# One fused language-model layer on one core: the same steps in another periodic order and another last turn

## The chip, the cores and the metric

The program runs on 1 core of one Trainium2 chip. The metric is the time of one execution in device microseconds (us).

## The reference

2048 token ids (4 sequences of 512) go through three stages. (1) A row of the embedding table, plus a bias. (2) A layer norm and an RWKV-7 attention block with 4 heads of 64: six mixes of each token with the one before it, projections r, k, v, low-rank paths for decay, gate and rates, a recurrence over a 64 x 64 state in each head, a norm over each head, a gate, an output projection, added to the residual. (3) A layer norm and a mixture of 8 experts, each token going to its best one.

```python
def step(S, xs):
    r_, w_, k_, v_, a_, b_ = xs
    sa = jnp.einsum('bhij,bhj->bhi', S, a_)
    S = S * w_[:, :, None, :] + sa[..., None] * b_[:, :, None, :] + v_[..., None] * k_[:, :, None, :]
    y = jnp.einsum('bhij,bhj->bhi', S, r_)
...
h = h + attn(layernorm(h))
idx = jnp.argmax(gates, axis=1); scores = jnp.max(gates, axis=1)
h = h + (gelu(x @ W1[idx] + b1[idx]) @ W2[idx] + b2[idx]) * scores      # x = layernorm(h)
```

## The kernel before, in words

All data are 32-bit floats. The 2048 tokens are cut into 8 slabs of 256 (`CH` = 2 tiles of 128 tokens). The recurrence is done in chunks: inside a slab a triangular system is inverted by doubling, and a state (`state`) is carried from slab to slab. So slab i+1 needs the state of slab i, while everything else of slab i+1 can be done ahead.

Nothing is scheduled by a compiler: each engine has its own program, written as one function `emit(step, i)` for it, and all engines walk the same list of steps given by `turns()`. A step has a part on one or several engines; an engine without a part in it passes over it. On each engine the instructions run strictly in the order of the list, and between engines they wait on counting semaphores. `ORDER` is a list of 58 entries `step:ahead`; in turn t (from -3 to 6) the entry is done for slab t + ahead, if there is such a slab. `LAST` is a list written out in full, which follows turn 6: the rest of slab 7, the routing of tokens to experts, and the 23 tiles of 128 sorted tokens of the experts.

The steps, with the lines by which the profile names them:

- F (first norm and mixes, slab t+2 or t+3). F.stats: VectorE L624, L627, L631, then GpSimd L324. F.rstd: ScalarE L418, L420. F.xn: VectorE L635, ScalarE L424. F.xT: TensorE transposes L1036, ScalarE copies L428, L431. F.xx: VectorE L640, L641 and two of the six mixes (helper `mixed`, L613).
- P (projections and factors, slab t+1 or t+2). P.k, P.r (TensorE L1007), P.v (L1014), P.lv (L1062 to L1065), P.lwa (L1087, L1088): each also has one mix of L613 on VectorE and copies on ScalarE (L436 to L459). P.norm: L1117, ScalarE L492 to L496. P.vga: L1093, L1094, ScalarE L464 to L470, GpSimd L331, L333. P.wup: L1019. P.key: VectorE L658 to L665. P.cum: TensorE L1112. P.decay: ScalarE L487, L488. P.lg: L1101. P.bP, P.ar, P.kP: VectorE L680, L670, L676. R.e: L1072, VectorE L793 to L798. P.Mb and P.Mk: TensorE L1151, and P.nb (L690) and P.mk (L706) take their results out on VectorE. P.t0: L696 to L702, which starts the doubling. P.tokk, P.tokb: TensorE L1026, ScalarE L504, L507. P.g: L1019, ScalarE L482, GpSimd L336. P.vc: VectorE L684, L686, GpSimd L340. P.q: GpSimd L344, L346, L349.
- Q (the doubling, then the state). Q.X0, Q.T0, Q.X1, ... Q.T4 are a chain: a product on TensorE (X: L1163, L1177, L1191, L1205, L1218; T: L1170, L1184, L1198, L1212, L1225), and after each a step on VectorE (X: a mask, L710, L719, L728, L737; T: an add and a transpose, L714/716, L723/725, L732/734, L741/743, then L747), which the next product waits for. Q.W: L1236, L1247. Q.A: L1259, L1269. Q.S: L1277, L1283, and VectorE adds the state, L751, L754. Q.X0 of the next slab uses the same PSUM bank as the state, and waits for L751.
- O and N (output of slab t-1 or t). O.sq: ScalarE L519. O.red: VectorE L757. O.yn: VectorE L760, GpSimd L357, L359. O.zT: L1292, ScalarE L569. O.out: L1014. O.add: VectorE L772. N.st, N.rs, N.lm: second norm (L776, L780; L530, L532; L785). Z.l: L1081, VectorE L803. Z.c: eight small operations of VectorE, L808 to L817, which pick the best expert.
- E: a fold of two weights, done once. G and H: the routing, for the first six slabs and the last two (G.cnt is L1321 and L1322; G.rows and H.rows give the lists at L898). T: the expert tiles. T.f: GpSimd fetches rows (L389). T.n (L951), T.x (TensorE L1355, ScalarE L561), T.h (L1368, VectorE L955, ScalarE L565), T.o (L1381, VectorE L963, L967), T.s: GpSimd scatters a tile of the output (L381).

ScalarE needs a table of functions (L406) for sigmoid and another for exp and ln: `use(name)` puts a load wherever the set in use changes along the list.

Of the kernel before, what the change touches and what calls it, by code (L numbers as in the profile page):

```python
# [45 lines left out]

ORDER = """O.zT:-1 F.xT:2 E.turn:2 Q.X2:0 F.xx:2 P.vga:1 E.out:1 Q.T2:0 P.wup:1 Q.W:0 P.key:1 Q.X3:0 F.stats:3 P.cum:1 Q.T3:0 P.decay:1 P.bP:1
O.out:-1 P.ar:1 P.lg:1 P.kP:1 O.add:-1 Q.X4:0 P.k:2 R.e:1 Q.T4:0 N.st:-1 P.Mb:1 P.nb:1 Q.A:0 P.Mk:1 P.t0:1 P.mk:1 Q.S:0  # L50
F.rstd:3 N.rs:-1 P.q:0 O.sq:0 P.tokk:1 E.fold:2 F.xn:3 P.tokb:1 O.red:0 Q.X0:1 P.g:1 P.r:2 E.norm:3 N.lm:-1 O.yn:0 Q.T0:1 P.norm:2
P.v:2 Q.X1:1 P.vc:1 P.lv:2 Q.T1:1 P.lwa:2 Z.c:-2""".split()
LAST = """P.rt:7 Q.X2:7 Z.l:5 Z.c:5 Q.T2:7 P.q:7 G.dif:0 G.exp:0 G.cnt:0 Q.X3:7 O.zT:6 G.rank:0 Q.T3:7 G.score:0 Z.l:6 Q.X4:7 G.own:0
Q.T4:7 Q.W:7 Q.A:7 Z.c:6 Q.S:7 O.out:6 O.sq:7 G.list:0 O.red:7 O.yn:7 G.turn:0 O.add:6 G.rows:0 N.st:6 O.zT:7 T.f:0 Z.l:7
N.rs:6 O.out:7 N.lm:6 Z.c:7 T.n:0 O.add:7 N.st:7 N.rs:7 T.n:1 T.x:0 H.dif:0 H.exp:0 H.cnt:0 N.lm:7 H.rank:0 T.n:2 T.h:0
T.x:1 T.x:2 H.score:0 H.list:0 H.own:0 T.o:0 H.turn:0 T.h:1 T.n:3 T.n:4 T.s:0 H.rows:0 T.h:2 T.o:1 T.x:3 T.o:2 T.f:1
T.x:4 T.h:3 T.s:1 T.n:5 T.h:4 T.x:5 T.n:6 T.o:3 T.n:7 T.x:6 T.s:2 T.h:5 T.x:7 T.n:8 T.o:4 T.h:6 T.s:3
T.n:9 T.o:5 T.s:4 T.x:8 T.h:7 T.o:6 T.x:9 T.s:5 T.s:6 T.n:10 T.h:8 T.o:7 T.x:10 T.n:11 T.s:7 T.h:9 T.o:8
T.x:11 T.h:10 T.s:8 T.n:12 T.o:9 T.x:12 T.h:11 T.n:13 T.o:10 T.s:9 T.s:10 T.x:13 T.n:14 T.h:12 T.n:15 T.o:11 T.x:14
T.h:13 T.s:11 T.n:16 T.o:12 T.s:12 T.x:15 T.h:14 T.o:13 T.x:16 T.n:17 T.h:15 T.x:17 T.o:14 T.h:16 T.s:13 T.n:18 T.n:19  # L60
T.o:15 T.x:18 T.n:20 T.h:17 T.s:14 T.x:19 T.s:15 T.n:21 T.o:16 T.h:18 T.x:20 T.s:16 T.o:17 T.h:19 T.x:21 T.o:18 T.s:17
T.s:18 T.h:20 T.o:19 T.n:22 T.h:21 T.s:19 T.x:22 T.o:20 T.s:20 T.h:22 T.o:21 T.s:21 T.o:22 T.s:22""".split()
# [1400 lines left out]
```

How the kernel before makes its waits and increments, by code:

```python
        def after(engine, name, n, most=None):  # L222
            if n > 0:
                engine.wait_ge(s[name], n if most is None else min(n, most))
# [19 lines left out]
        @block.sync  # L246
# [6 lines left out]
            sp.dma_start(w_sb["r"], W[0]).then_inc(s["wr_in"], 16)  # L253
            sp.dma_start(w_sb["v"], W[2]).then_inc(s["weights_in"], 16)
            for dst, src in ((v1_sb, v1), (w1_sb, w1), (a1_sb, a1), (g1_sb, g1)):
                sp.dma_start(dst, src[:, :, :]).then_inc(s["weights_in"], 16)
            for dst, src, rows in ((w2_sb, w2, 65), (a2_sb, a2, 128), (v2_sb, v2, 33), (g2_sb, g2, 128)):
                sp.dma_start(dst[0:rows, :], src[:, :]).then_inc(s["weights_in"], 16)
            sp.dma_start(w_sb["o"], W[3]).then_inc(s["weights_in"], 16)
            sp.dma_start(wo_sb, wo_t[:, :, :]).then_inc(s["wol_in"], 16)
            sp.wait_ge(s["zeroed"], 1)
            sp.dma_start(kept[0:1, :], zero_row[0:1, :]).then_inc(s["trash_in"], 16)
            sp.wait_ge(s["rows_in1"], 16 * CH)
            for e in range(HELD):
# [3 lines left out]
            def keep(i):  # L270
                of = kept[1 + i * CH * 128:1 + (i + 1) * CH * 128, :].rearrange("(c p) x -> p c x", p=128)
                sp.wait_ge(s["slab_ok"], i + 1)
                sp.dma_start(of[:, :, 0:C], res[:, i * CH:(i + 1) * CH, :]).then_inc(s["first_kept" if i < G1 else "late_kept"], 16)
# [12 lines left out]
            for i in range(G1):  # L286
                keep(i)
            sp.wait_ge(s["tokb_ok"], SLABS)
            sp.wait_ge(s["g_ok"], SLABS)
```

## Time and profile before

| | us |
|---|---|
| median of 3 runs | 449.76 (448.59 to 451.45) |
| the profiled execution | 448.2 |
| its span, first to last instruction | 446.4 |
| TensorE busy | 387.6 (87%) |
| VectorE busy | 331.3 (74%) |
| ScalarE busy | 213.6 (48%) |
| GpSimd busy | 180.1 (40%) |

The profile is of one execution. PE is TensorE's matmul, PEld its weight load, DVE is VectorE, ACT ScalarE, POOL GpSimd, SP SyncE. A row of a timeline gives the start, the duration, engine, line, output and input, the number of instructions merged in it, and in brackets the idle time before it and what ended that.

### The profile page before, as it was taken

How to read it: one execution, taken by the hardware profiler on the slowest of the kernel's cores; microseconds unless marked ns; L12 is line 12 of the kernel's file. 1: busy time of each engine (PE TensorE's matmuls, PEld its weight loads, DVE VectorE, ACT ScalarE, POOL GpSimd, SP SyncE). 2: the span in 40 equal slices, each digit the busy share in tenths (PEclk: the TensorE clock that was granted, in tenths of full speed). 3: DMA queues.
4: the chain of work that ended last, by engine and by line, in shares of the span. 5: the costliest groups of instructions: out<-in, count | busy, mean ns of one | idle time of the engine just before them, and what ended most of it. 6: DMA issues, size and time to landing. Idle time of an engine off the chain costs nothing.

```text
span 446.4 us, 19573 instructions
## 1 busy us (share of the span) xinstructions
PE 387.6 (87%) x8623; PEld 324.7 (73%) x8623; DVE 331.3 (74%) x786; ACT 213.6 (48%) x409; POOL 180.1 (40%) x161
## 2 busy tenths in 40 slices
...
GB/s 266 289 230 1 2 3 4 4 3 5 26 4 4 27 5 4 26 3 4 27 4 5 26 3 5 3 28 70 179 164 84 170 222 186 219 189 218 81 37 24
DMA packets 14000, 31.89 MB, mean 71 GB/s; under 512 B 4121, under 2 KB 7068, under 8 KB 13788
## 3 DMA queue, kind: packets, MB, share of 16 engines
...
q8 instruction: 69, 1.13, 1.1%
...
## 4 chain that ended last, share of the span: by engine, by line
PE 37%; DVE 25%; issue 16%; POOL 9%; ACT 7%; DMA 3%; POOLq 0%; DVEq 0%; ACTq 0%
PE ps L1007 6%; PE ps L1014 5%; POOL out L381 4%; POOL arena L389 4%; DVE arena L613 3%; PE ps L1019 2%; DVE arena L690 2%; DVE arena L696 2%; DVE arena L706 2%; PE ps L1117 2%; PE ps L1236 2%; DVE arena L658 1%; PE ps L1163 1%; PE ps L1177 1%; PE ps L1170 1%
## 5 line engine op out<-in xcount | busy, mean ns | idle before, releaser
L613 DVE SCALAR_TENSOR_TENSOR arena<-arena 128x256 f32<-128x256 f32 x96 | 54.1, 611 | 2.2 <-PE ps L1065 1.9
L1368 PE MATMUL ps<-arena 128*128 128x128 f32 x368 | 46.4, 282 | 2.2 <-ACT arena L561 2.2
L1368 PEld LDWEIGHTS ps<-arena 128*128 128x128 f32 x368 | 45.0, 198 | 2.7 <-issue 2.3
L1381 PE MATMUL ps<-arena 128*128 x184 | 44.2, 383 | 3.0 <-DVE arena L963 1.5
L406 ACT ACT_TABLE_LOAD x34 | 43.6, 1283 | 1.3 <-PEq L1455 0.8
L381 POOL DMA_INDIRECT out<-arena x23 | 22.5, 978 | 53.0 <-DVE arena L967 52.4
L565 ACT ACTIVATE arena<-arena 128x512 f32<-128x512 f32 x23 | 14.5, 630 | 60.2 <-DVE arena L955 60.2
L1381 PEld LDWEIGHTS ps<-arena 128*128 128x128 f32 x184 | 33.2, 190 | 8.3 <-issue 4.8
L1007 PE MATMUL ps<-arena 128*128 128x256 f32 x128 | 35.8, 429 | 2.4 <-DVE arena L613 2.4
L389 POOL DMA_INDIRECT arena<-kept,arena x23 | 22.6, 981 | 25.1 <-DVE arena L898 17.4
L1007 PEld LDWEIGHTS ps<-arena 128*128 128x128 f32 x128 | 26.8, 215 | 6.9 <-issue 2.5
L1014 PE MATMUL ps<-arena 128*128 128x256 f32 x128 | 31.3, 385 | 0.6 <-DVE arena L803 0.4
L336 POOL TENSOR_TENSOR arena<-arena 128x512 f32<-128x512 f32 x8 | 8.7, 1092 | 56.1 <-ACT arena L482 56.1
L963 DVE TENSOR_TENSOR arena<-ps,arena 128x256 f32<-128x256 f32 x23 | 9.8, 425 | 28.3 <-PE ps L1381 28.3
L1014 PEld LDWEIGHTS ps<-arena 128*128 128x128 f32 x128 | 23.6, 190 | 7.5 <-issue 4.7
L955 DVE TENSOR_TENSOR arena<-ps,arena 128x512 f32<-128x512 f32 x23 | 15.9, 691 | 16.0 <-PE ps L1368 16.0
L331 POOL TENSOR_TENSOR arena<-arena 128x512 f32<-128x512 f32 x8 | 13.2, 1653 | 35.7 <-ACT arena L470 35.7
L1151 PE MATMUL ps<-arena 64*64 64x128 f32 x512 | 21.4, 281 | 3.6 <-DVE arena L690 1.4
L1036 PE MATMUL ps<-arena 128*128 128x128 f32 x32 | 5.4, 295 | 17.6 <-ACT arena L424 17.2
L1151 PEld LDWEIGHTS ps<-arena 64*64 64x64 f32 x512 | 13.9, 131 | 8.9 <-PE ps L1151 5.2
L312 POOL DMA_INDIRECT arena<-table,arena x16 | 15.8, 986 | 9.2 <-DMA arena<-tokens 4.6
L344 POOL TENSOR_TENSOR arena<-arena 128x512 f32<-128x512 f32 x8 | 8.4, 1044 | 27.3 <-DVE arena L793 26.6
...
## 6 DMA issues: line engine op xcount, KB each, us to landing
...
arena<-kept,arena POOLq DMA_INDIRECT x23, 3.6
out<-arena POOLq DMA_INDIRECT x23, 2.7
```

Of the source, the lines that this page charges most:

```text
L312: pool.indirect_dma_start(out=res[:, t, :], out_offset=None, in_=table[:, :], in_offset=bass.IndirectOffsetOnAxis(ap=ids[:, t:t + 1], axis ...
L381: pool.indirect_dma_start(out=out[:, :], out_offset=bass.IndirectOffsetOnAxis(ap=(rows_u if i < FIRST else out_u)[:, i:i + 1], axis=0), in ...
L389: pool.indirect_dma_start(out=x_s[q % XB], out_offset=None, in_=kept[0:1 + 128 * (T1 if q < FIRST else TILES), :], in_offset=bass.Indirect ...
L406: A.preload_act_table_set(name)
L565: A.activation(hT[i % 2], h_pre[i % 2], ACT.Gelu).then_inc(s["act_ok"], 1)
L613: last = V.scalar_tensor_tensor(out=mix[j % 3][:, p, :], in0=xx[:, p, :], scalar=mixed_by[MIXES[j]][:, p:p + 1], in1=xT[:, p, :], op0=ALU. ...
L955: V.tensor_tensor(h_pre[b], ps[:, 2 + b, :].rearrange("p (m t) -> p m t", m=HC), W1_s[i % WB][:, 2 * HID:2 * HID + HC].unsqueeze(2).broadc ...
L1007: last = mul(pair(ps[:, bank, :], h2), w[:, kt, h2 * 128:(h2 + 1) * 128], src[:, kt, :], start=kt == 0, stop=kt == 1)
L1014: last = mul(ps[:, bank, c * C:(c + 1) * C], src[:, kt, c * 128:(c + 1) * 128], w[:, kt, :], start=kt == 0, stop=kt == 1)
L1151: last = mul(ps[half(e), 2 + c, h * 2 * SL:(h + 1) * 2 * SL], pair(src, h2)[half(hp), b * SL:(b + 1) * SL], ar[par][half(hp), h2, b, :], s ...
L1368: last = mul(ps[:, 2 + b, m * 128:(m + 1) * 128], W1_s[i % WB][:, p * HID + m * 128:p * HID + (m + 1) * 128], x_sT[b][:, p, :], start=p == ...
L1381: last = mul(ps[:, 1, b * C:(b + 1) * C], hT[b][:, m, :], W2_sb[:, bass.ds(e * (HC * C) + m * C, C)], start=m == 0, stop=m == HC - 1)
```

## The change

The two tables `ORDER` and `LAST` are replaced; no instruction's operands, no semaphore and no buffer changes. `ORDER` has the same 58 steps; some are done one turn earlier or later (P.lv, P.lwa and E.turn, P.vc, N.lm, Z.c, which by this stand at the other end of the list), and most change their place in the turn.

```diff
-ORDER = """O.zT:-1 F.xT:2 E.turn:2 Q.X2:0 F.xx:2 P.vga:1 E.out:1 Q.T2:0 P.wup:1 Q.W:0 P.key:1 Q.X3:0 F.stats:3 P.cum:1 Q.T3:0 P.decay:1 P.bP:1
...
+ORDER = """P.lv:1 Q.X2:0 P.lwa:1 P.vc:0 F.xT:2 Q.T2:0 F.xx:2 P.vga:1 O.zT:-1 Z.c:-3 E.fold:2 P.wup:1 Q.X3:0 Q.W:0 P.key:1 Q.T3:0 P.cum:1
...
-LAST = """P.rt:7 Q.X2:7 Z.l:5 Z.c:5 Q.T2:7 P.q:7 G.dif:0 G.exp:0 G.cnt:0 Q.X3:7 O.zT:6 G.rank:0 Q.T3:7 G.score:0 Z.l:6 Q.X4:7 G.own:0
...
+LAST = """Z.l:5 Z.c:4 Q.X2:7 Z.c:5 P.rt:7 P.q:7 G.dif:0 Q.T2:7 P.vc:7 G.exp:0 O.zT:6 Q.X3:7 G.cnt:0 Q.T3:7 Z.l:6 Q.X4:7 N.lm:5
...
```

TensorE in a turn of the loop, before, from Q.T2 (L1198) to Q.X4 (L1218). L1236 and L1247 are Q.W, L1205 is Q.X3, L1212 is Q.T3, L1112 is P.cum, L1014 here O.out:

```order
L1198 MATMUL ps<-arena 32x32 x32
L1019 MATMUL ps<-arena 128x256 x2
L1236 MATMUL ps<-arena 64x64 x32
L1247 MATMUL ps<-arena 64x64 x32
L1205 MATMUL ps<-arena 32x32 x32
L1112 MATMUL ps<-arena 128x128 x4
L1212 MATMUL ps<-arena 32x32 x32
L1014 MATMUL ps<-arena 128x256 x4
L1101 MATMUL ps<-arena 128x256 x2
L1218 MATMUL ps<-arena 32x32 x16
```

The same place now:

```order
L1292 MATMUL ps<-arena 128x128 x4
L1019 MATMUL ps<-arena 128x256 x2
L1205 MATMUL ps<-arena 32x32 x32
L1236 MATMUL ps<-arena 64x64 x32
L1247 MATMUL ps<-arena 64x64 x32
L1212 MATMUL ps<-arena 32x32 x32
L1112 MATMUL ps<-arena 128x128 x4
L1101 MATMUL ps<-arena 128x256 x2
L1218 MATMUL ps<-arena 32x32 x16
```

Q.X3 moved from behind Q.W to ahead of it, Q.T3 follows Q.W, P.cum comes behind Q.T3, and O.out behind Q.X4.

VectorE in a turn of the loop, before, from the end of P.t0 (L702) to Q.T0 (L714): P.mk is L706, the state L751 and L754, the mask of Q.X0 L710:

```order
L702 STREAM_TRANSPOSE arena<-arena 128x256
L706 TENSOR_TENSOR arena<-ps,arena 128x1024
L751 TENSOR_TENSOR arena<-ps,arena 128x2x2x128
L754 TENSOR_TENSOR arena<-arena 128x512
L635 SCALAR_TENSOR_TENSOR arena<-arena 128x2
L636 SCALAR_TENSOR_TENSOR arena<-arena 128x2
L757 TENSOR_REDUCE arena<-arena 128x8
L710 TENSOR_TENSOR arena<-ps,arena 128x256
L613 SCALAR_TENSOR_TENSOR arena<-arena 128x256 x2
```

The same place now:

```order
L702 STREAM_TRANSPOSE arena<-arena 128x256
L751 TENSOR_TENSOR arena<-ps,arena 128x2x2x128
L754 TENSOR_TENSOR arena<-arena 128x512
L710 TENSOR_TENSOR arena<-ps,arena 128x256
L706 TENSOR_TENSOR arena<-ps,arena 128x1024
L714 TENSOR_TENSOR arena<-ps,arena 128x256
L716 STREAM_TRANSPOSE arena<-arena 128x256
L757 TENSOR_REDUCE arena<-arena 128x8
L613 SCALAR_TENSOR_TENSOR arena<-arena 128x256 x2
```

P.mk moved from ahead of the state's add to behind the mask of Q.X0, and O.red behind Q.T0.

VectorE around P.key (L658 to L665) before, where L737 is the mask of Q.X3 and L741 the add of Q.T3:

```order
L640 TENSOR_TENSOR arena<-arena 128x8x63
L641 TENSOR_TENSOR arena<-arena 128x8
L613 SCALAR_TENSOR_TENSOR arena<-arena 128x256 x4
L732 TENSOR_TENSOR arena<-ps,arena 128x256
L734 STREAM_TRANSPOSE arena<-arena 128x256
L658 TENSOR_TENSOR arena<-arena 128x512
L660 TENSOR_TENSOR arena<-arena 128x512
L662 SCALAR_TENSOR_TENSOR arena<-arena 128x512
L665 TENSOR_TENSOR arena<-arena 128x512
L737 TENSOR_TENSOR arena<-ps,arena 128x256
```

The same place now:

```order
L640 TENSOR_TENSOR arena<-arena 128x8x63
L641 TENSOR_TENSOR arena<-arena 128x8
L613 SCALAR_TENSOR_TENSOR arena<-arena 128x256 x4
L808 MAX arena<-arena 128x8 x2
L812 MAX_INDEX arena<-arena 128x8 x2
L815 CAST arena<-arena 128x2
L817 TENSOR_TENSOR arena<-arena 128x16
L737 TENSOR_TENSOR arena<-ps,arena 128x256
L658 TENSOR_TENSOR arena<-arena 128x512
L660 TENSOR_TENSOR arena<-arena 128x512
L662 SCALAR_TENSOR_TENSOR arena<-arena 128x512
L665 TENSOR_TENSOR arena<-arena 128x512
```

The mask of Q.X3 moved ahead of P.key, Q.T2 ahead of F.xx, and Z.c (in turns 3 to 6) between F.xx and that mask; it stood behind Q.T1 before, in turns 2 to 6. The smaller moves that the prediction speaks of: on GpSimd P.q (L344 to L349) stood behind Q.T3's L353 and ahead of P.g (L336), and now follows P.g directly, so that L336, P.q and O.yn are six operations in a row; on ScalarE the load for F.rstd stood behind Q.A's copy and now stands behind Q.X4's, ahead of P.k. In `LAST`, G.list and O.out:6 change places on TensorE, G.rank on VectorE moves from ahead of Q.T3 to behind it, T.x:0 moves behind H.exp and H.cnt, and T.f:1 from behind T.s:0 to behind T.s:1.

## Rows read from the trace of the kernel before

**Rows 1.** Windows: length, busy PE, PEld, DVE, ACT, POOL (instructions), PEclk, DMA, GB/s.

```profile
53.20:87.44 34.24, 31.52 (x989) 25.44 (x989) 28.30 (x55) 22.32 (x40) 13.05 (x10) 1.00 0.02 4
87.44:123.07 35.63, 33.97 (x1001) 27.55 (x1001) 31.87 (x62) 23.37 (x44) 14.66 (x12) 1.00 0.04 11
123.07:158.26 35.19, 33.76 (x1000) 27.46 (x1001) 31.88 (x64) 23.34 (x44) 14.66 (x12) 1.00 0.04 11
158.26:193.45 35.19, 33.60 (x1000) 27.46 (x1001) 32.88 (x72) 23.35 (x44) 14.68 (x12) 1.00 0.04 12
...
263.75:297.42 33.67, 31.68 (x981) 25.53 (x981) 27.49 (x57) 19.45 (x34) 13.42 (x11) 1.00 0.04 12
...
301.40:322.50 21.10, 19.50 (x537) 18.17 (x538) 15.99 (x79) 1.41 (x4) 7.61 (x7) 0.53 0.38 113
```

**Rows 2.** Timeline of TensorE, turn 2.

```profile
133.41 0.66 PE L1292 MATMUL ps<-arena 128*128 128x128 f32 x4
133.91 0.60 PE L1036 MATMUL ps<-arena 128*128 128x128 f32 x4
...
135.14 0.48 PE L1093 MATMUL ps<-arena 33*128 33x256 f32 x1
...
136.20 0.75 PE L1198 MATMUL ps<-arena 32*32 32x32 f32 x64
136.88 1.13 PE L1019 MATMUL ps<-arena 65*128 65x256 f32 x4
...
143.94 0.75 PE L1212 MATMUL ps<-arena 32*32 32x32 f32 x64 [0.62 <-DVE arena L737]
...
156.69 1.09 PE L1026 MATMUL ps<-arena 128*128 128x128 f32 x8
158.26 0.74 PE L1163 MATMUL ps<-arena 32*32 32x32 f32 x64 [0.48 <-DVE arena L751]
```

**Rows 3.** Who waited for whom, 90 to 275 us (in total, times, longest).

```profile
PE ps L1163 <- DVE arena L751: 2.8, 5, 0.8
```

**Rows 4.** Timeline of VectorE, turns 1 to 3.

```profile
124.64 0.87 DVE L613 SCALAR_TENSOR_TENSOR arena<-arena 128x256 f32<-128x256 f32 x2
...
128.16 2.17 DVE L613 SCALAR_TENSOR_TENSOR arena<-arena 128x256 f32<-128x256 f32 x2
...
135.91 0.68 DVE L640 TENSOR_TENSOR arena<-arena 128x504 f32<-128x504 f32 x1 [0.23 <-ACT arena L431]
...
138.30 0.41 DVE L732 TENSOR_TENSOR arena<-ps,arena 128x256 f32<-128x256 f32 x1
...
153.84 1.17 DVE L696 TENSOR_TENSOR arena<-arena 128x512 f32<-128x512 f32 x1
...
156.34 1.19 DVE L706 TENSOR_TENSOR arena<-ps,arena 128x1024 f32<-128x1024 f32 x1
157.44 0.67 DVE L751 TENSOR_TENSOR arena<-ps,arena 128x512 f32<-128x512 f32 x1
...
169.52 0.19 DVE L808 MAX8 arena<-arena 128x8 f32<-128x8 f32 x2
...
170.45 0.42 DVE L728 TENSOR_TENSOR arena<-ps,arena 128x256 f32<-128x256 f32 x1
```

**Rows 5.** Timeline of GpSimd, turn 2.

```profile
153.19 1.28 POOL L349 TENSOR_TENSOR arena<-arena 128x512 f32<-128x512 f32 x1
```

**Rows 6.** Timeline of VectorE, ahead of turn 0, GpSimd at rest.

```profile
50.72 0.69 DVE L696 TENSOR_TENSOR arena<-arena 128x512 f32<-128x512 f32 x1
```

**Rows 7.** Timeline of ScalarE, turn 2.

```profile
132.49 1.28 ACT L406 ACT_TABLE_LOAD   x1
133.78 0.38 ACT L458 ACTIVATE arena<-ps 64x256 f32<-64x256 f32 x1
```

**Rows 8.** Timeline of TensorE, the first expert tile.

```profile
340.05 3.65 PE L1368 MATMUL ps<-arena 128*128 128x128 f32 x16 [2.25 <-ACT arena L561]
```

**Rows 9.** Timeline of VectorE, expert tiles.

```profile
366.41 0.48 DVE L967 SCALAR_TENSOR_TENSOR arena<-arena 128x256 f32<-128x256 f32 x1 [1.43 <-DMA out<-arena]
```

More of the change, by code:

```diff
@@ L43 @@
 LN_EPS, GN_EPS, KEY_LEAST = 1e-5, 0.00064, 1e-24
-ORDER = """O.zT:-1 F.xT:2 E.turn:2 Q.X2:0 F.xx:2 P.vga:1 E.out:1 Q.T2:0 P.wup:1 Q.W:0 P.key:1 Q.X3:0 F.stats:3 P.cum:1 Q.T3:0 P.decay:1 P.bP:1
-O.out:-1 P.ar:1 P.lg:1 P.kP:1 O.add:-1 Q.X4:0 P.k:2 R.e:1 Q.T4:0 N.st:-1 P.Mb:1 P.nb:1 Q.A:0 P.Mk:1 P.t0:1 P.mk:1 Q.S:0
-F.rstd:3 N.rs:-1 P.q:0 O.sq:0 P.tokk:1 E.fold:2 F.xn:3 P.tokb:1 O.red:0 Q.X0:1 P.g:1 P.r:2 E.norm:3 N.lm:-1 O.yn:0 Q.T0:1 P.norm:2
-P.v:2 Q.X1:1 P.vc:1 P.lv:2 Q.T1:1 P.lwa:2 Z.c:-2""".split()
@@ L53 @@
-LAST = """P.rt:7 Q.X2:7 Z.l:5 Z.c:5 Q.T2:7 P.q:7 G.dif:0 G.exp:0 G.cnt:0 Q.X3:7 O.zT:6 G.rank:0 Q.T3:7 G.score:0 Z.l:6 Q.X4:7 G.own:0
[L54 to L62, printed above, removed]
+ORDER = """P.lv:1 Q.X2:0 P.lwa:1 P.vc:0 F.xT:2 Q.T2:0 F.xx:2 P.vga:1 O.zT:-1 Z.c:-3 E.fold:2 P.wup:1 Q.X3:0 Q.W:0 P.key:1 Q.T3:0 P.cum:1
```

12 lines of the change are left out of this document (added).

## The prediction, made before the changed kernel ran

> **What bounds the kernel now.** I read the windows first, cut at the starts of Q.X0, so that one window is one turn of the loop [rows 1]. Five turns are all but the same: turn 2 takes 35.19 us with TensorE busy 33.76 us and VectorE 31.88 us, turn 3 again 35.19 us with VectorE at 32.88 us. So TensorE's own work is the floor of a turn, VectorE comes close behind, and neither is full: the turn is lost where one waits for the other. 1.4 us of a turn is TensorE not busy. Then the timeline of TensorE [rows 2] says where: 0.62 us ahead of Q.T3 (L1212), which waits for VectorE's mask of Q.X3 (L737), and 0.48 us ahead of Q.X0 (L1163), which waits for the add of the state (L751). The list of waits has the second five times in the loop's middle, 2.8 us in all [rows 3]. The rest, 0.3 us, is spread over groups that run a little longer. Third, the timeline of VectorE around these two places [rows 4]: L751 stands right behind P.mk (L706), whose result nobody needs before the next turn, and the mask of Q.X3 stands behind the four operations of P.key.
>
> That two turns have the same length although one holds Z.c, 0.93 us of VectorE (169.52 to 170.45, [rows 4]), shows that VectorE has slack there, and that at L751 it has none.
>
> **The change part by part.** Every instruction stays, so each term is a wait that goes or comes. I hold the two engines against each other over the one stretch that decides: from the end of Q.T2 on TensorE to the start of the next Q.X0.
>
> TensorE's side. Before, Q.T2 ended at 136.88 and Q.X0 started at 158.26, 21.38 us, with the two waits in it, so 20.3 us of work [rows 2]. Now P.vga (135.14 to 136.20, 1.06 us) and O.zT (133.41 to 133.91, 0.50 us) fall behind Q.T2 and so into the stretch, and P.tokb, half of the 1.09 us of L1026, leaves it: 20.3 + 1.06 + 0.50 - 0.55 = 21.3 us.
>
> VectorE's side. Before, it ran from Q.T2's result at 138.30 to the end of L751 at 158.11, 19.8 us [rows 4]. Now F.xx (135.91 to 138.30, 2.39 us) comes into the stretch, as it stands behind Q.T2. P.mk (L706, 156.34 to 157.44, 1.10 us) leaves it. And P.q leaves it on GpSimd. L696 took 1.17 us beside P.q's L349 [rows 4, 5], and 0.69 us when GpSimd was at rest [rows 6]: 0.5 us less. The sum is 19.8 + 2.4 - 1.1 - 0.5 = 20.6 us, plus 0.1 us for the hand-over: 20.7 us against TensorE's 21.3 us. So in a turn without Z.c, Q.X0 waits for nothing. With Z.c, which now lies in this stretch, it is 21.6 us: a wait of 0.3 us. One more thing may come in. L353 of Q.T3 and L324 of F.stats change places on GpSimd, and L353 may then run beside L624. I price it like L696, 0.5 us, and count it half.
>
> The mask of Q.X3 now stands ahead of P.key, and Q.W, the longest step, lies between Q.X3 and Q.T3. The 0.62 us go. P.key then delays the VectorE part of Q.T3. On TensorE P.cum and P.lg (2.1 us) cover that, and Q.X4 is free about when it is asked for: 0 in a turn without Z.c, up to 0.3 us with it. The two waits are partly one delay of VectorE seen twice; as both together I take 0.6 us for a turn with Z.c.
>
> New waits at the turn's seam. Only P.lv (1.0 us) lies between Q.T1 and Q.X2 now, as long as VectorE's add and transpose take; and P.vga follows P.lwa more closely. GpSimd now has P.g, P.q and O.yn in a row, so the mixes of P.r and P.v on VectorE both stand beside a busy GpSimd. A clean pair of L613 takes 0.87 us, one beside it 2.17 us [rows 4]: up to 1.3 us more for P.r's, in a part of the turn where VectorE has idle time (it waited there for Q.T0 and Q.X1). I take 0.3 us a turn for the whole seam, with 0 and 1.3 us as ends.
>
> So a turn without Z.c takes 33.8 + 0.3 = 34.1 us, and one with Z.c 33.8 + 0.3 + 0.6 = 34.7 us, rounded up to 34.8 for the uncertain L624. By turns, from [rows 1]:
>
> - turn 0, 34.24 us: bound by VectorE; P.mk's 1.10 us leaves its path: -1.1.
> - turn 1, 35.63 to 34.1: -1.5. Turn 2, 35.19 to 34.1: -1.1.
> - turns 3 to 5, 35.2 to 34.8: -0.4 each, -1.2.
> - turn 6, 33.67 us with TensorE busy 31.68: 2.0 us of waits, of which P.mk's place and P.q's removal take off 1.1 + 0.5 on VectorE; I take -1.3.
> - ahead of turn 0: E.turn and E.fold move ahead of F.xT and P.k, +0.7 us at the first and -0.7 at the second; 0.
> - `LAST`: the chain Q.X0 to Q.S of slab 7 keeps its fillers, in other gaps. G.rank no longer stands ahead of Q.T3's add, and G.list no longer behind O.out:6; T.x:0 now stands behind H.exp. The first expert product waited 2.25 us [rows 8] for a copy that stands behind the last norm, and that norm comes earlier. Between 0 and -1.6 I take -0.8.
> - the expert tiles are TensorE's own work, unchanged. T.s:1 is now issued ahead of T.f:1's six fetches, so that its buffer is free when L967 wants it, which waited 1.43 us for it [rows 9]. TensorE feels a part only: -0.5 of up to -1.4.
>
> Sum: -1.1 - 1.5 - 1.1 - 1.2 - 1.3 - 0.8 - 0.5 = -7.5 us. The profiled execution took 448.2 us, so 440.7 us. The median of the runs shown, 449.76, lies 1.6 us above it, and on that footing the forecast is 449.8 - 7.5 = 442.3 us. The ends of the terms: if every turn came down to TensorE's floor and the last two terms were whole, -12.5 us; if the seam cost 1.3 us in each of seven turns, 7 us of the gain would be gone.
>
> **ScalarE's loads.** Those for P.decay, P.lg and F.rstd now come almost in a row, and P.k's copies are behind them. A load takes 1.28 us, and the tanh behind it starts at 133.78, as the load ends [rows 7]. With these durations I reckon that F.rstd is done about 2 us before VectorE wants it (L635), so the loads cost nothing; what they would cost if they held ScalarE longer is a rival below.
>
> **The rivals.**
> - VectorE takes over. The waits for L751 and L737 go, but Z.c, the mixes beside GpSimd and L624 fill VectorE until the turn is 35.2 us again. For it: VectorE is at 32.88 us of 35.19 in a turn with Z.c, and about 1 us more of being slowed is possible. Against it: P.mk's move takes 1.1 us off just the path that ended last. Only turns 0 and 6 and the tail keep a part: -2 to -3 us, 447 us.
> - Slower: one mechanism, GpSimd's six operations in a row. P.g waits for ScalarE's copy, and P.q (three operations) is queued ahead of O.yn (two). Behind them stand P.lv and P.vc, for whose result Q.W waits. Six of 1.1 to 1.3 us are some 7 us from P.g's copy, and by my reckoning they leave about 3 us before Q.W wants P.vc. If GpSimd and VectorE slow each other on both sides (each operation of 1.1 us by 1 us, as L613's pair by 1.3 us), 6 us are added and Q.W waits up to 3 us. It decides from 3 us of slowing on. At 1.5 us a turn above the forecast, seven turns give +10 and the time is 452 to 453 us.
> - Slower: ScalarE's three loads. It decides when they take 2 us more together. If each held ScalarE for one more load's time, 3 x 1.28 = 3.8 us, L635 and all behind it on VectorE would be 1.8 us late, and seven turns 13 us longer: 455 us. Against it is the tanh that starts right behind the load [rows 7]. The Trainium skill (ScalarE: Activation LUTs, What ACT_TABLE_LOAD costs) speaks for it: it puts a drain of about 1.38 us on top of each load, and by that the three would be 4.1 us later and the time an estimated 457 us. The row shows no such drain between a load and the next function.
> - The clock. Behind the loop the granted clock is 0.53 over 21 us, with TensorE busy 19.5 us, at the lower level of 1.2 GHz for nearly all of it [rows 1]. Ahead of the fall TensorE worked in short groups of 32-wide products, with waits between. The new order has fewer waits there (P.tokb and Z.l fill two). If the clock held at 2.4 GHz, up to a third of the 19.5 us would go: -5 more, 437 us. The narrow products are the same, so I hold the fall to come again.
> - The change doesn't do what it says: no, every engine's list is built from the same two tables.
>
> **How the numbers follow.** The forecast 0.53; the clock 0.09; VectorE takes over, 447 us, 0.26; slower through GpSimd 0.10, through the loads 0.02. A measurement here can tell about 1%, 4.5 us, from no change. Faster by over 1% (under 445.3 us) is the forecast and the clock, 0.62; slower by over 1% (over 454.3) takes part of the two slower cases, whose milder forms stay within 1%, 0.08; the rest, 0.30, lies within 1%. The range that holds the time 8 times in 10 goes from the clock's case to just above no change: 436.5 to 450.5 us.
>
> **What would show it.** In the trace after: turns of 34.1 us (1 and 2) and 34.8 us (3 to 5) between starts of L1163; no wait of L1212 for L737; the wait of L1163 for L751 near zero in turns 1 and 2 and some tenths in turns 3 to 5; VectorE busy about 1 us more a turn. Turns of 35 us with L1163 still waiting for L751 are the first rival. A wait of L1236 for L340 is the second. The granted clock behind the loop settles the fourth. Idle time behind ScalarE's loads, with L635 waited for, is the third.

## The result, and the profile after

| | before | after |
|---|---|---|
| median of 13 runs each, us | 450.73 | 447.45 |
| lowest to highest | 448.20 to 453.53 | 445.03 to 450.20 |
| the profiled execution | 448.2 | 449.5 |
| from start of slab 0's Q.X0 to start of slab 7's | 244.2 | 241.5 |

The ratio of the kernel after to the kernel before is 0.9929, 95% interval 0.9900 to 0.9957: 3.2 us faster, where 7.5 us was forecast. The profiled execution of the kernel after lies 2.0 us above its own median, that of the kernel before 2.5 us below its own, so the length of the stage behind the loop is judged by medians, and only its waits are read from the traces.

Windows of the kernel after, cut at the starts of Q.X0 as in [rows 1], with the same columns; the last is the stretch from there to the first expert product, 42.63 us before:

```profile
52.68:85.68 33.00, 31.81 (x988) 25.13 (x988) 25.66 (x54) 21.96 (x39) 10.69 (x7) 1.00 0.02 4
85.68:120.40 34.72, 33.74 (x1005) 27.06 (x1001) 32.66 (x61) 23.06 (x42) 15.09 (x12) 1.00 0.04 12
120.40:154.42 34.02, 33.85 (x1004) 27.24 (x1001) 32.36 (x63) 23.48 (x44) 15.10 (x12) 1.00 0.04 12
154.42:189.83 35.41, 34.08 (x1000) 27.21 (x1001) 32.86 (x72) 23.59 (x44) 14.28 (x12) 1.00 0.04 11
189.83:225.24 35.41, 34.19 (x1000) 27.28 (x1001) 33.14 (x72) 23.48 (x44) 14.27 (x12) 1.00 0.04 11
225.24:261.56 36.32, 34.05 (x1000) 27.29 (x1000) 31.61 (x65) 20.70 (x39) 12.96 (x11) 1.00 0.04 11
261.56:294.20 32.64, 31.32 (x992) 25.09 (x989) 28.47 (x57) 19.13 (x34) 13.79 (x11) 1.00 0.04 12
294.20:340.20 46.00, 35.57 (x872) 31.36 (x869) 34.59 (x132) 9.38 (x25) 17.22 (x16) 0.75 0.37 120
```

Turn 2 is 34.02 us, TensorE's floor: the order can do what was forecast. Turns 3 to 5 are longer than before. The waits say where. Who TensorE waited for in 50 to 300 us, before (in total, times, longest):

```profile
PE ps L1163 <- DVE arena L751: 4.6, 7, 1.0
PE ps L1212 <- DVE arena L737: 2.5, 5, 0.6
PE ps L1151 <- DVE arena L690: 1.4, 1, 1.4
PE ps L1191 <- DVE arena L725: 0.8, 2, 0.4
```

And after:

```profile
PE ps L1191 <- DVE arena L725: 3.2, 4, 1.0
PE ps L1170 <- issue: 1.4, 2, 1.0
PE ps L1151 <- DVE arena L690: 0.9, 1, 0.9
PE ps L1212 <- issue: 0.8, 1, 0.8
...
PE ps L1163 <- DVE arena L751: 0.2, 1, 0.2
```

The two waits of the forecast are gone. In their place Q.X2 (L1191) waits for the transpose of Q.T1 (L725) in turns 3 to 6, and "issue", time in which TensorE waited for nothing that the profile shows, has grown from 1.5 to 3.3 us over all its rows. VectorE around that transpose, turn 4:

```profile
196.20 0.67 DVE L760 SCALAR_TENSOR_TENSOR arena<-ps,arena 128x512 f32<-128x512 f32 x1
196.80 1.97 DVE L613 SCALAR_TENSOR_TENSOR arena<-arena 128x256 f32<-128x256 f32 x2
198.69 1.24 DVE L785 SCALAR_TENSOR_TENSOR arena<-arena 128x2 f32<-128x2 f32 x1
199.86 0.41 DVE L723 TENSOR_TENSOR arena<-ps,arena 128x256 f32<-128x256 f32 x1
200.30 0.45 DVE L725 STREAM_TRANSPOSE arena<-arena 128x256 f32<-128x256 f32 x1
...
207.74 1.03 DVE L815 CAST arena<-arena 128x2 f32<-128x2 uint32 x1
```

GpSimd beside them:

```profile
197.03 1.45 POOL L357 TENSOR_TENSOR arena<-arena 128x512 f32<-128x512 f32 x1
198.56 1.35 POOL L359 TENSOR_TENSOR arena<-arena 128x512 f32<-128x512 f32 x1
...
207.47 1.27 POOL L331 TENSOR_TENSOR arena<-arena 128x512 f32<-128x512 f32 x1 [3.52 <-ACT arena L470]
```

TensorE, the same place:

```profile
200.80 0.75 PE L1191 MATMUL ps<-arena 32*32 32x32 f32 x64 [0.77 <-DVE arena L725]
```

One very small operation is the one to look at. N.lm, L785, works on 2 numbers a partition, and took 0.15 us in every turn before. Now it starts 0.13 us behind GpSimd's L359, and ends when that ends, at 199.9. The new order puts it directly ahead of Q.T1's add, on the chain that TensorE waits for. Z.c's cast L815, 0.17 us before, is held in the same way by L331, but Q.T3, which follows, has over 1 us to spare.

In the last turn of the kernel after the same happens several times in a row. VectorE has the casts of Z.c and the two operations of G.dif (L838, L841) ahead of Q.T2's add (L732), while GpSimd does O.yn and P.q, and TensorE's Q.X3 (L1205) waits for the transpose behind them:

```profile
303.01 1.12 DVE L815 CAST arena<-arena 128x2 f32<-128x2 uint32 x1
...
305.92 1.16 DVE L838 TENSOR_TENSOR arena<-arena 128x96 f32<-128x96 f32 x1
307.12 1.31 DVE L841 TENSOR_TENSOR arena<-arena 128x96 f32<-128x96 f32 x1
```

```profile
309.29 1.08 PE L1205 MATMUL ps<-arena 32*32 32x32 f32 x64 [2.44 <-DVE arena L734]
```

Before, where G.dif stood behind Q.T2's add, they took 0.17, 0.22 and 0.26 us, and this wait was not there.

### The profile page after: what moved, and what is told of

Same layout as the page of the kernel before. It is cut to its first block, busy times and chain, and to the rows that moved or that the text cites. A ratio compares the mean times of both kernels' runs of the same rounds, so it can differ in the third digit from the quotient of the medians.

```text
span 447.7 us, 19573 instructions
## 1 busy us (share of the span) xinstructions
PE 390.2 (87%) x8623; PEld 323.5 (72%) x8623; DVE 334.8 (75%) x786; ACT 214.2 (48%) x409; POOL 180.4 (40%) x161
## 4 chain that ended last, share of the span: by engine, by line
PE 52%; DVE 18%; issue 14%; POOL 9%; ACT 3%; DMA 2%; POOLq 0%; DVEq 0%; ACTq 0%
POOL out L381 5%; PE ps L1007 5%; PE ps L1014 5%; POOL arena L389 4%; DVE arena L613 4%; PE ps L1151 3%; PE ps L1019 3%; PE ps L1236 3%; PE ps L1247 3%; PE ps L1112 2%; PE ps L1093 2%; PE ps L1087 2%; PE ps L1101 2%; PE ps L1170 1%; PE ps L1212 1%
## 5 line engine op out<-in xcount | busy, mean ns | idle before, releaser
L613 DVE SCALAR_TENSOR_TENSOR arena<-arena 128x256 f32<-128x256 f32 x96 | 58.9, 660 | 5.0 <-PE ps L1007 2.5
L1368 PE MATMUL ps<-arena 128*128 128x128 f32 x368 | 48.1, 287 | 0.6 <-ACT arena L561 0.6
L1368 PEld LDWEIGHTS ps<-arena 128*128 128x128 f32 x368 | 46.5, 203 | 1.4 <-issue 0.9
L336 POOL TENSOR_TENSOR arena<-arena 128x512 f32<-128x512 f32 x8 | 8.7, 1091 | 94.6 <-ACT arena L482 94.6
L1381 PEld LDWEIGHTS ps<-arena 128*128 128x128 f32 x184 | 33.5, 192 | 6.7 <-issue 3.1
L1007 PE MATMUL ps<-arena 128*128 128x256 f32 x128 | 35.0, 425 | 1.6 <-DVE arena L613 1.6
L1014 PE MATMUL ps<-arena 128*128 128x256 f32 x128 | 32.0, 394 | 0.4 <-DVE arena L803 0.4
L1007 PEld LDWEIGHTS ps<-arena 128*128 128x128 f32 x128 | 26.7, 215 | 5.7 <-issue 1.7
L1014 PEld LDWEIGHTS ps<-arena 128*128 128x128 f32 x128 | 24.2, 194 | 7.3 <-issue 3.8
L331 POOL TENSOR_TENSOR arena<-arena 128x512 f32<-128x512 f32 x8 | 16.4, 2055 | 27.8 <-ACT arena L470 27.8
L1151 PEld LDWEIGHTS ps<-arena 64*64 64x64 f32 x512 | 14.3, 132 | 8.4 <-PE ps L1151 5.2
L1236 PE MATMUL ps<-arena 64*64 64x64 f32 x512 | 18.3, 230 | 0.0
L1236 PEld LDWEIGHTS ps<-arena 64*64 64x64 f32 x512 | 17.3, 145 | 0.4
```

The costliest lines, as they stand in the source:

```text
L331: P.tensor_tensor(v2nd[par], v2nd[par], vgate, ALU.mult).then_inc(s["vs_ok"], 1)
L613: last = V.scalar_tensor_tensor(out=mix[j % 3][:, p, :], in0=xx[:, p, :], scalar=mixed_by[MIXES[j]][:, p:p + 1], in1=xT[:, p, :], op0=ALU. ...
L1007: last = mul(pair(ps[:, bank, :], h2), w[:, kt, h2 * 128:(h2 + 1) * 128], src[:, kt, :], start=kt == 0, stop=kt == 1)
L1014: last = mul(ps[:, bank, c * C:(c + 1) * C], src[:, kt, c * 128:(c + 1) * 128], w[:, kt, :], start=kt == 0, stop=kt == 1)
L1151: last = mul(ps[half(e), 2 + c, h * 2 * SL:(h + 1) * 2 * SL], pair(src, h2)[half(hp), b * SL:(b + 1) * SL], ar[par][half(hp), h2, b, :], s ...
L1236: last = mul(ps[half(e), bank, c * C + h * HS:c * C + (h + 1) * HS], m_k[half(e), c * H + h, part * SL:(part + 1) * SL], vc[par][half(e), ...
```

## The experiments

All were run in five rounds against the kernel before.

| run | ratio | 95% |
|---|---|---|
| e1_loop_alone | 0.9914 | 0.9887 to 0.9941 |
| e2_last_alone | 1.0019 | 0.9991 to 1.0047 |
| e3_nlm_at_rest | 0.9831 | 0.9795 to 0.9867 |
| e4_nlm_and_old_last | 0.9838 | 0.9803 to 0.9873 |
| e5_yn_later | 0.9930 | 0.9900 to 0.9960 |
| e6_mk_alone | 1.0059 | 1.0025 to 1.0093 |
| e7_x3_alone | 1.0135 | 1.0085 to 1.0184 |
| e8_zc_at_rest | 0.9861 | 0.9811 to 0.9910 |
| e9_mk_covered | 0.9980 | 0.9943 to 1.0018 |
| e10_x3_covered | 1.0149 | 1.0100 to 1.0199 |
| e11_both_covered | 1.0082 | 1.0045 to 1.0119 |
| e12_nlm_one_input | 0.9844 | 0.9791 to 0.9896 |
| e13_mk_back | 0.9914 | 0.9881 to 0.9947 |
| e14_vga_back | 1.0028 | 1.0000 to 1.0057 |
| e15_pq_back | 0.9958 | 0.9933 to 0.9983 |
| e16_best | 0.9835 | 0.9796 to 0.9873 |

### Loop, last turn, and N.lm

The first three split the change; in the third one entry moves.

```diff
 e1: against the kernel after, whose ORDER it keeps
-LAST = """Z.l:5 Z.c:4 Q.X2:7 Z.c:5 P.rt:7 P.q:7 G.dif:0 Q.T2:7 P.vc:7 ...
+LAST = """Z.c:4 P.rt:7 Q.X2:7 N.lm:5 P.vc:7 Z.l:5 Z.c:5 Q.T2:7 P.q:7 G.dif:0 ...
```

> The new ORDER with the old LAST (P.vc:7, N.lm:5 and Z.c:4, which the new ORDER leaves to LAST, are added near its start). My theory: the new LAST cost about 3 us, because it puts N.lm, Z.c and G.dif of VectorE beside GpSimd's run of P.g, P.q, O.yn, and ahead of the chain Q.T1 to Q.X3; the loop keeps its gain of 3.2 us. So 5 to 6 us below the kernel before, ratio 0.988, with 42 to 43 us from Q.X0 of slab 7 to the first expert product. Rival, that the last turn's length is set by the clock and not by its order: 3 us below before, ratio 0.993, and still 45 to 46 us there.

e2 is the kernel before with the new LAST, less the three steps that the old ORDER does.

> The old ORDER with the new LAST (without P.vc:7, N.lm:5, Z.c:4, which the old ORDER does). My theory: P.q and O.yn of slab 6 are further apart in the old order and N.lm:5 is not there, so part of the slowing is absent: G.dif still stands ahead of Q.T2, 1 to 2 us slower than before, ratio 1.003. If the prediction's term for LAST (-0.8) was right, 0.998.

```diff
 e3: the kernel after
-... Q.T4:0 R.e:1 P.Mb:1 ... P.v:2 N.lm:-2 Q.T1:1
+... Q.T4:0 R.e:1 N.lm:-2 P.Mb:1 ... P.v:2 Q.T1:1
```

> The kernel after, with N.lm:-2 moved from ahead of Q.T1 to behind R.e, where GpSimd is at rest. My theory: L785 takes 0.15 us there instead of 1.24, and the wait of Q.X2 (L1191) for L725, 3.2 us in four turns, goes. About 2.5 us below the kernel after, 5.5 below before, ratio 0.988. Rival, that VectorE is full in these turns and Z.c is what fills it: the wait only moves on to Q.X3, Q.T3 or Q.X0, and the time is that of the kernel after, ratio 0.993.

e4 joins the edits of e1 and e3.

> Both: N.lm where GpSimd is at rest, and the old LAST. My theory: the two gains add up, 8 us below before, ratio 0.982. Rival (neither matters): 0.993.

e1 came 3.9 us below before, which its theory (5 to 6) missed: the old last turn is worth nothing that can be told from the kernel after. e2 says the same from the other side: it is not told from before, and the 0.998 of the forecast's term for LAST lies just outside its interval. So the new LAST is neither a gain nor a loss that these runs can tell. e3 came at 442.5 us, 7.6 below before, more than its theory's 5.5: one operation of 0.15 us, moved, was worth 1% of the program, 4.4 us against the kernel after, give or take 2 us by the two intervals. Its row in turn 4 of e3:

```profile
219.26 0.14 DVE L785 SCALAR_TENSOR_TENSOR arena<-arena 128x2 f32<-128x2 f32 x1
```

Turns 3 and 4 are 34.7 us there, and the rival (the wait only moves on) is out. e4 adds nothing to e3; its theory, that two gains add up, missed.

By the two traces the loop gives 1.8 us of the 4.4 (239.7 us from Q.X0 of slab 0 to that of slab 7, after 241.5), less than the 3.2 us of waits that N.lm made, since turns 1 and 2 came out 0.3 us longer each and turn 5's issue gap too. The rest lies behind the loop, where e3 takes 42.5 us from Q.X0 of slab 7 to the first expert product, and the kernel after 46.0. There N.lm stood ahead of Q.T1 of slab 7 too: 1.1 us of wait in the kernel after, against 0.6 in e3. And the casts and G.dif behind it now start later in GpSimd's operations, or miss them. Q.X3's wait of 2.44 us is down to 0.25:

```profile
302.40 0.25 DVE L838 TENSOR_TENSOR arena<-arena 128x96 f32<-128x96 f32 x1
```

```profile
304.69 1.07 PE L1205 MATMUL ps<-arena 32*32 32x32 f32 x64 [0.25 <-DVE arena L734]
```

These two waits are 2.7 of the 3.5 us. That is read from one trace of each; no run separates the last turn's part of the 4.4 us.

### Is it GpSimd, or the place?

```diff
 e5: the kernel after, O.yn moved, N.lm left in its place
-... Q.X1:1 P.norm:2 O.yn:0 E.turn:3 P.v:2 N.lm:-2 Q.T1:1
+... Q.X1:1 P.norm:2 E.turn:3 P.v:2 N.lm:-2 Q.T1:1 O.yn:0
```

> The kernel after with N.lm left where it stands, and O.yn:0 (VectorE L760 and GpSimd L357, L359) moved from ahead of it to behind Q.T1, so that GpSimd is at rest when L785 runs. My theory (L785 is held up by GpSimd's operation that runs at that moment, not by its place): L785 takes 0.15 us in its old place and Q.X2's wait for L725 is under 0.3 us. GpSimd's two operations then run beside the mixes of P.lv (0.92 us) and make them 1.5 to 2 us, so part of the gain goes to a wait of Q.T2: 3 to 7 us below before, ratio 0.984 to 0.993. Rival (the place itself, or its wait for N.rs, costs the time): L785 stays above 1 us.

```profile
197.23 0.15 DVE L785 SCALAR_TENSOR_TENSOR arena<-arena 128x2 f32<-128x2 f32 x1
198.38 0.43 DVE L723 TENSOR_TENSOR arena<-ps,arena 128x256 f32<-128x256 f32 x1 [1.00 <-PE ps L1184]
...
199.79 1.88 DVE L613 SCALAR_TENSOR_TENSOR arena<-arena 128x256 f32<-128x256 f32 x2
```

In the place that it has in the kernel after, but with GpSimd at rest, L785 takes 0.15 us, and L723 behind it now waits for TensorE instead of the other way round. The rival (the place itself) is out. O.yn's GpSimd part then slows P.lv's mixes (1.88 us), and Q.T2 waits 2.7 us in six turns: the price moved on, and the time is that of the kernel after, the lower end of what was expected.

```diff
 e12: the kernel after
-V.scalar_tensor_tensor(out=less_mean2[:, rows], in0=moments2[:, rows, 0], scalar=-1.0, in1=rstd2[:, rows], ...)
+for t in range(i * CH, (i + 1) * CH):
+    last = V.tensor_scalar(less_mean2[:, t:t + 1], moments2[:, t, 0:1], rstd2[:, t:t + 1], -1.0, ALU.mult, ALU.mult)
```

> The kernel after with N.lm in its place beside GpSimd, its one operation of two tensor inputs (scalar_tensor_tensor, 128x2) replaced by two tensor_scalar of one tensor input (128x1) with the factor as a per-partition scalar. If only operations of two SBUF inputs are held up, they take 0.15 us each and the time is that of e3_nlm_at_rest, 0.984. If an operation of one input is held up too (Z.c's cast of 128x2 was, 1.03 us), the first takes 1.1 us and the time is that of the kernel after, 0.993. I hold the second for likelier, 0.65.

I had held the wrong outcome for likelier. VectorE and, in the second fence, GpSimd, turn 4 of e12 (its lines behind N.lm are one higher):

```profile
195.78 0.32 DVE L786 TENSOR_SCALAR arena<-arena 128x1 f32<-128x1 f32 x2
196.15 0.43 DVE L723 TENSOR_TENSOR arena<-ps,arena 128x256 f32<-128x256 f32 x1
```

```profile
195.66 1.35 POOL L359 TENSOR_TENSOR arena<-arena 128x512 f32<-128x512 f32 x1
```

Beside the same L359 the two operations of one tensor input take 0.32 us together and are not held. The time is that of e3. So what is held is decided by the operation and its operands, and not by its place or its size alone. The Trainium skill (SBUF — State Buffer, Who interferes with whom) has it: a VectorE instruction with two inputs in SBUF contends with a GpSimd instruction that reads SBUF, the pair of ports is an exclusive lock, and "issue order, not op shape, decides who blocks". By that, L785 behind L359 costs all that is left of L359, however small it is, and that is what the rows of the kernel after show (1.24 us). L760, with one input in PSUM, took 0.67 us beside GpSimd there. The same section lets a cast or a tensor_scalar of one input take both ports in some modes, and contend then: L815's cast of two numbers, 1.03 us, agrees; the tensor_scalar of one number was not held. One of eight numbers was: P.vc's L686, with one tensor input, takes 0.17 us with GpSimd at rest, and in slab 7 of e3 it ends when GpSimd's L349 ends, at 306.2:

```profile
305.23 1.02 DVE L686 TENSOR_SCALAR arena<-arena 128x8 f32<-128x8 f32 x1
```

```profile
304.96 1.27 POOL L349 TENSOR_TENSOR arena<-arena 128x512 f32<-128x512 f32 x1
```

So one tensor input is not enough by itself; e12 shows it for a tensor_scalar of a single number a partition.

### Z.c

```diff
 e8: e3, and
-... O.zT:-1 Z.c:-3 E.fold:2 ... R.e:1 N.lm:-2 P.Mb:1 ...
+... O.zT:-1 E.fold:2 ... R.e:1 N.lm:-2 Z.c:-3 P.Mb:1 ...
```

> N.lm and Z.c both behind R.e, where GpSimd is at rest. L815 takes 0.17 us there instead of 1.03. In the kernel after TensorE waits for nothing behind Z.c in turns 3 to 5 (Q.T3 has 1.6 us to spare), so my theory is that this is worth little beside the version with N.lm alone: 0 to 1 us less than that, ratio to before 0.982. Rival (Z.c's slowed cast is what made turns 3 to 5 longer than turn 2): 2 us less, ratio 0.978.

Behind R.e the cast takes 0.17 us (218.74) and the ratio is that of e3 within the interval. My theory held, the rival (Z.c's slowed cast made the turns longer) is out. Z.c itself still stands ahead of L751 here, and Q.X0 waits for L751 four times, 1.6 us in all, so e8 prices the slowed cast and not Z.c's own time.

### The parts alone, on the kernel before

```diff
 e6
-... P.t0:1 P.mk:1 Q.S:0 ... Q.X0:1 P.g:1 P.r:2 ...
+... P.t0:1 Q.S:0 ... Q.X0:1 P.g:1 P.mk:1 P.r:2 ...
 e9: e6, and
-... F.xn:3 P.tokb:1 O.red:0 ... P.mk:1 P.r:2 E.norm:3 N.lm:-1 O.yn:0 Q.T0:1 ...
+... F.xn:3 O.red:0 ... P.mk:1 Q.T0:1 P.tokb:1 P.r:2 E.norm:3 N.lm:-1 O.yn:0 ...
 e7
-... P.wup:1 Q.W:0 P.key:1 Q.X3:0 F.stats:3 ...
+... P.wup:1 Q.X3:0 Q.W:0 P.key:1 F.stats:3 ...
 e10: e7, and
-O.zT:-1 F.xT:2 E.turn:2 Q.X2:0 F.xx:2 P.vga:1 E.out:1 Q.T2:0 P.wup:1 ...
+F.xT:2 E.turn:2 Q.X2:0 P.vga:1 E.out:1 Q.T2:0 F.xx:2 O.zT:-1 P.wup:1 ...
 e11: e9 and e10
```

> The kernel before with one step moved: P.mk from ahead of Q.S to behind the mask of Q.X0 and P.g. By the prediction's own term P.mk's 1.1 us leave the path that sets the end in turns 0 to 6. The waits of Q.X0 for L751 were 4.6 us in seven turns, so at most 4.6 us go: 3 to 4.5 us below before, ratio 0.991, the wait of L1163 for L751 near zero. Rival, that VectorE is full and 1.1 us later in the turn costs the same: 0, ratio 1.000.

> The kernel before with one step moved: Q.X3 from behind Q.W and P.key to ahead of Q.W. The wait of Q.T3 (L1212) for L737, 2.5 us in five turns, goes. As VectorE still ends the turn at L751, my theory is that the wait there grows by as much: 0 to 1.5 us below before, ratio 0.998. Rival (the two waits add up, each is worth its own length): 2.5 us below, ratio 0.9945.

> The kernel before with P.mk behind the mask of Q.X0 (as in e6_mk_alone, 1.0059), and with Q.T0 and P.tokb put between P.g and P.r, as the kernel after has them. In e6 TensorE waited 5.4 us in seven turns for P.mk (L1007 for L706), since P.r's product needs the bank that P.mk empties. My theory: Q.T0 and P.tokb (1.2 us of TensorE) cover P.mk, that wait goes, and the 4.6 us of Q.X0's wait for L751 go with it: 3 to 5 us below before, ratio 0.991. Rival (VectorE is full, and its wait shows at some next place): 1.000 to 1.006 again.

> The kernel before with Q.X3 ahead of Q.W and P.key (as in e7_x3_alone, 1.0135), and with F.xx and O.zT moved behind Q.T2, as in the kernel after. In e7 Q.X3 waited 6.3 us in six turns for VectorE's part of Q.T2 (L734). My theory: with F.xx no longer ahead of it on VectorE and O.zT beside P.wup on TensorE this wait goes. P.mk still stands ahead of L751, so Q.X0's wait (4.6 us) stays or grows: 0 to 2 us below before, ratio 0.998. Rival (Q.X3's place is worth its 2.5 us of wait whatever is behind): 0.9945.

> The edits of e9_mk_covered and e10_x3_covered together on the kernel before, with N.lm, Z.c, P.q and the last turn as before. My theory: both waits of the loop are gone and TensorE is the bound, 34.1 us in turns 1 to 5: 6 to 8 us below before, ratio 0.984, about as e3_nlm_at_rest. Rival (gains overlap, VectorE takes over): the same as the better of the two, 0.991.

All five missed their theories. e6's row of waits:

```profile
PE ps L1007 <- DVE arena L706: 5.4, 7, 1.0
```

P.r's product (L1007) needs the bank that P.mk empties. With nothing between P.g and P.r on TensorE, P.mk's move turns 4.6 us of wait for L751 into 5.4 us for L706. e7's:

```profile
PE ps L1205 <- DVE arena L734: 6.3, 6, 1.2
```

Q.X3 comes too close behind Q.T2. With cover for both (e9, e11) these two waits are gone, and yet e9 gained only 0.9 us, not told from nothing, and e11 lost 3.7 us. In e9 the waits for VectorE fell from 9.9 to 4.1 us, but "issue" rose from 1.5 to 5.1, and its loop is only 0.8 us shorter than before. Three rows of it:

```profile
PE ps L1170 <- issue: 1.5, 2, 0.8
PE ps L1212 <- issue: 1.0, 1, 1.0
PE ps L1205 <- issue: 1.0, 3, 0.4
```

In e10 and e11 F.xx stands behind Q.T2 while P.vga stands ahead of it, so F.xx's four mixes run beside P.vga's GpSimd operations. In e11:

```profile
177.18 3.71 DVE L613 SCALAR_TENSOR_TENSOR arena<-arena 128x256 f32<-128x256 f32 x4
```

They take 1.67 us in the kernels before and after. And Q.X2, ahead of which O.zT no longer stands, waits 3.3 us in seven turns for L725 in both; before it was 0.8.

### The parts taken back, one at a time, from e3

```diff
 e13
-... P.tokk:1 P.t0:1 Q.S:0 O.sq:0 P.Mk:1 Q.X0:1 P.g:1 P.mk:1 Q.T0:1 ...
+... P.tokk:1 P.Mk:1 P.t0:1 P.mk:1 Q.S:0 O.sq:0 Q.X0:1 P.g:1 Q.T0:1 ...
 e14
-... F.xT:2 Q.T2:0 F.xx:2 P.vga:1 O.zT:-1 ...
+... F.xT:2 P.vga:1 Q.T2:0 F.xx:2 O.zT:-1 ...
 e15
-... Q.S:0 O.sq:0 ... O.red:0 P.q:0 P.r:2 ...
+... Q.S:0 P.q:0 O.sq:0 ... O.red:0 P.r:2 ...
```

> e3_nlm_at_rest (0.9831) with P.Mk and P.mk back ahead of Q.S, as before. My theory: VectorE is then 1.1 us late at L751 in each turn and Q.X0 waits 0.5 to 1 us for it in seven turns: 4 to 6 us more than e3, ratio 0.995. Rival (VectorE has slack now, as P.q no longer slows L696): within 1 us of e3, 0.985.

> e3_nlm_at_rest with P.vga back ahead of Q.T2. GpSimd's L331 and L333 then run beside F.xx's four mixes. My theory: these take 3.7 us instead of 1.67, as in e10 and e11, VectorE is 2 us later in a turn and Q.X0 waits for it: 5 to 8 us more than e3, ratio 0.998. Rival (P.key's L658, 1.24 us, is then free of the slowing, and the two cancel): 0.986.

> e3_nlm_at_rest with P.q back behind Q.S, as before. My theory: L696 takes about 1.2 instead of 0.69 us again, 0.5 us in each turn on the path to L751, and the mixes at the seam get shorter, which is worth nothing: 1 to 3 us more than e3, ratio 0.988. Rival (VectorE's slack at L751 covers it): 0.983.

Against e3's 0.9831 they cost 0.83%, 1.97% and 1.27% of some 450 us: P.mk 3.7 us, P.vga 8.9 us, P.q 5.7 us, each give or take 2 us by the intervals. Their loops are longer than e3's by 5.1, 9.9 and 4.3 us. The rivals are out in all three. The theories gave 4 to 6, 5 to 8 and 1 to 3 us: the first two came near, and P.q is worth more than its theory. e13's first wait, then e15's L696 and e14's mixes and its wait:

```profile
PE ps L1163 <- DVE arena L751: 5.7, 7, 1.0
```

```profile
188.72 0.90 DVE L696 TENSOR_TENSOR arena<-arena 128x512 f32<-128x512 f32 x1
```

```profile
173.19 3.70 DVE L613 SCALAR_TENSOR_TENSOR arena<-arena 128x256 f32<-128x256 f32 x4
```

```profile
PE ps L1093 <- ACT arena L459: 3.9, 7, 1.1
```

In e14 P.vga is both too early for ScalarE's copy of P.lwa (3.9 us of waits) and beside the mixes. In e15 Q.X0 waits 4.2 us for L751 again, and Q.S 1.6 us for a copy of ScalarE (L516), which I had not foreseen. L696 takes 1.12 us on average in e15's turns 2 to 5 and 0.69 in e3's.

Summed over all rows of 50 to 300 us, TensorE's waits for other engines and its issue time stand so:

| | before | after | e3 | e12 | e9 | e11 | e13 | e14 | e15 |
|---|---|---|---|---|---|---|---|---|---|
| for VectorE and ScalarE, us | 9.9 | 6.4 | 4.1 | 3.4 | 4.1 | 9.1 | 8.0 | 8.8 | 8.5 |
| issue, us | 1.5 | 3.3 | 2.8 | 2.2 | 5.1 | 4.6 | 3.0 | 4.1 | 3.0 |

### The best version

> The kernel after with N.lm as two operations of one input (as in e12_nlm_one_input) and Z.c behind R.e (as in e8_zc_at_rest). I expect no more than either alone, since Z.c's cast was worth nothing: ratio 0.983.

It came as expected, 0.9835, and is not told from e3, e4, e8 or e12. All but e8, whose interval touches that of the kernel after, beat both kernels. The simplest is e3: the kernel after with N.lm behind R.e.

## Why the prediction was right or wrong

The direction, the two waits that would go and the floor of a turn were right. The size was not: 3.2 us for 7.5, the loop 2.7 us for the 6.2 forecast over turns 0 to 6. The two moves that the forecast was built on did what it said; a term that it had small was not small.

- **The step that failed: "New waits at the turn's seam".** It put the seam at 0.3 us a turn and saw GpSimd's six operations in a row, but priced only the mixes of P.r and P.v. It did not ask which other operations of VectorE come to stand beside that run, because N.lm was too small to be on the list. N.lm's move to just ahead of Q.T1 makes 3.2 us of waits in turns 3 to 6, and moving it away is worth 4.4 us in all by e3. With N.lm elsewhere the time is 442.5 us, where the forecast had 442.3. That the two are so close is in part luck: e3's loop gains 4.5 us where 6.2 was forecast, and some 3 us come behind the loop, where 1.3 was.
- **Turns 0 to 2.** -1.1, -1.5, -1.1 forecast; -1.24, -0.91, -1.17 came. Turn 1 holds an issue gap of 0.8 us (L1212); before, the same turn had two, of 1.0 us together. The forecast took turn 1 down to 34.1 us as if its gaps would go, and gave no reason; one stayed, in e3 too (0.9 us, turn 1 at 35.0).
- **Turns 3 to 5.** 34.8 us forecast, 35.41, 35.41 and 36.32 came: +0.2, +0.2 and +1.2 us instead of -0.4 each. In the first two it is N.lm; in turn 5 an issue gap of 1.05 us (L1170) is added. In e3, with N.lm out of the way, turns 3 and 4 take 34.7 us and Q.X0 waits 0.25 us for L751 in each, as the term said; turn 5, with an issue gap of 1.3 us, takes 35.7. In the kernel after, Z.c grew to about 1.8 us and Q.T3 did not wait for it. Whether Z.c's time is what sets 34.7 apart from turn 2's 34.3 no run shows, as e8 leaves it ahead of L751.
- **Turn 6.** -1.3 forecast. 33.67 us became 32.64, -1.0, in spite of 0.98 us of wait behind N.lm.
- **P.mk's 1.1 us.** The term was right in sign and too large: e13 gives 3.7 us in seven turns by the medians and 5.1 by the loops, 0.5 to 0.7 us a turn. VectorE was late by 1.1 us, but TensorE waited for only a part.
- **P.q's 0.5 us** for L696 was about right for the operation, but e15 gives 5.7 us by the medians and 4.3 by the loops, 0.6 to 0.8 us a turn, as a copy of ScalarE is then late too.
- **The mask of Q.X3 ahead of P.key.** L737's wait went. That it depends on O.zT, P.vga and F.xx behind Q.T2 was not said; alone it costs 6 us (e7), and with O.zT and F.xx but without P.vga 7 us (e10). I took these fillers as a cost of 1.56 us in the sum of TensorE's side, while they cover VectorE's part of Q.T2. What the move is worth inside the whole order no run shows, as none takes it back from e3.
- **P.vga behind Q.T2** was only a term of TensorE's work. By e14 it is the most valuable of the three places taken back, 8.9 us, given that F.xx stands behind Q.T2 as well.
- **L624 beside L353** was priced at 0.5 us and counted half. It took 1.28 instead of 0.68 us in turns 1 to 4; L658 (1.24 for 1.55 on average) and L680 (0.85 for 1.28) gave that back.
- **`LAST`** at -0.8 and the tiles at -0.5: e1 and e2 show neither. VectorE's wait of 1.43 us for a scatter [rows 9] is gone in the kernel after, but a norm there (L951) waits 2.64 us for a fetch that is now issued later, and TensorE 0.70 and 1.17 us behind it.
- **The rivals.** "VectorE takes over" came nearest in time, 447 us, but its mechanism is out: L1163 waited 0.2 us for L751, not as before, and VectorE is held at one operation, not full. The slower case through Q.W is out: P.vc was ready at 203.95, Q.W started at 207.00, the 3 us that the prediction reckoned. But its cause, GpSimd's six operations in a row, is what held N.lm; the prediction had the right cause with the wrong path. ScalarE's loads cost nothing: no wait for them shows, and in turn 2 a load takes 1.28 us from 145.04 and the next function starts at 146.34, so the drain of the third rival isn't there. The clock fell again behind the loop: 0.96 in 300 to 304 us, 0.50 in 304 to 320.
